# Shared experts ahead of the routed ones, routed rows added into the output by accumulating scatters

**Trace summary.** One profiled execution on the slowest core, in us unless ns is written; L12 is line 12 of the kernel. 1 busy time (PEld: TensorE's weight loads), 2 busy tenths in 40 slices (PEclk: granted clock), 3 DMA queues, 4 the chain that ended last, 5 costly groups with the idle time before them and its releaser, 6 DMA issues.

```text
span 2856.8 us, 56178 instructions
## 1 busy us (share of the span) xinstructions
PE 2147.6 (75%) x13415; PEld 1360.4 (48%) x13416; DVE 1641.4 (57%) x4004; ACT 888.4 (31%) x1823; POOL 1463.3 (51%) x1596
## 2 busy tenths in 40 slices
PE   7416766767777666767588708699999999988887
PEld 7402433433333333333466602376767767655554
DVE  8663444443334444443588799456566666657666
ACT  8360101111010000100377600254544545533333
POOL 1227777777777777777244400233333333256665
PEclk9998888889887778888655555799999999999999
DMA  6077888887778888887244420565565555578887
GB/s 214 25 250 249 253 268 265 261 259 235 223 221 267 282 285 281 277 288 244 89 162 160 171 95 0 198 197 187 194 199 193 187 195 195 180 234 264 267 255 240
DMA packets 238023, 607.62 MB, mean 213 GB/s; under 512 B 31664, under 2 KB 50992, under 8 KB 233264
## 3 DMA queue, kind: packets, MB, share of 16 engines
q0 software_dynamic: 104960, 344.02, 39.1%
q1 hardware_dynamic: 96608, 193.88, 19.5%
q10 hardware_dynamic: 36432, 69.48, 6.8%
HBM read 471.98 MB, written 135.27 MB: 213 GB/s over the span
## 4 chain that ended last, share of the span: by engine, by line
PE 43%; issue 15%; DVE 15%; DMA 12%; POOL 9%; DVEq 3%; ACT 2%; POOLq 1%; ACTq 0%; SPq 0%; PEldq 0%
PE bank L1451 10%; PE bank L1469 10%; DMA arena<-ytab,idx 8%; PE bank L1325 7%; PE bank L1341 5%; POOL arena L531 4%; PE bank L1438 4%; DMA arena<-btab,idx 3%; DVE arena L1072 2%; POOL arena L624 2%; POOL r L552 2%; PE bank L1290 2%; PE bank L1509 1%; DVE sel L749 1%; PE bank L1429 1%
## 5 line engine op out<-in xcount | busy, mean ns | idle before, releaser
L531 POOL DMA_INDIRECT arena<-ytab,idx x896 | 870.0, 971 | 367.8 <-issue 175.4
L1325 PE MATMUL bank<-arena,sel 128*128 x1792 | 543.1, 436 | 310.3 <-POOLq L535 265.9
L1325 PEld LDWEIGHTS bank<-arena,sel 128*128 x1792 | 186.1, 104 | 642.5 <-issue 573.8
L747 DVE COPY idx<-src_i x448 | 86.0, 192 | 669.9 <-PE bank L1325 606.1
L1451 PE MATMUL bank<-big 128*128 128x256 f16 (+1 forms) x3792 | 437.6, 273 | 13.6 <-issue 12.3
L1451 PEld LDWEIGHTS bank<-big 128*128 128x128 f16 x3792 | 370.0, 98 | 91.2 <-issue 21.0
L1469 PE MATMUL bank<-big 128*128 128x512 f16 x1296 | 297.4, 379 | 0.5 <-DVE big L1007 0.5
L1147 ACT ACTIVATE agg_ts<-bank 128x512 f32<-128x512 f32 x49 | 29.3, 597 | 825.2 <-PE bank L1334 825.2
L595 POOL DMA_INDIRECT big<-xntab,idx x220 | 211.1, 959 | 125.7 <-POOL idx L591 89.1
L591 POOL COPY idx<-wraw 128x2 int32 (+1 forms) x110 | 20.2, 183 | 489.6 <-DVE big L997 331.2
L624 POOL DMA_INDIRECT arena<-btab,idx x196 | 202.1, 1031 | 119.2 <-DVE arena L1072 64.4
(11 more groups left out here) (248 smaller groups left out, 2796.2 us busy)
## 6 DMA issues: line engine op xcount, KB each, us to landing
btab<-big ACTq DMA_DIRECT2D x108, 512.0 KB, 4.6
wraw<-in_w SPq DMA_DIRECT2D x72, 512.0 KB, 6.9
wtab<-wspl SPq DMA_DIRECT2D x18, 1024.0 KB, 5.2
big<-wtab SPq DMA_DIRECT2D x18, 1024.0 KB, 5.0
arena<-ytab,idx POOLq DMA_INDIRECT x896, 3.8
big<-in_x SPq DMA_DIRECT2D x7, 1792.0 KB, 18.5
ytab<-arena SPq DMA_DIRECT2D x49, 256.0 KB, 2.0
yself<-ytab ACTq DMA_DIRECT2D x49, 256.0 KB
```

What stands on the lines that cost most here:

```text
L531: pool.indirect_dma_start(rows[:, k, :], None, ytab, bass.IndirectOffsetOnAxis(ap=idx[:, k:k + 1], axis=0)).then_inc(s_gather[q], 16)
L1325: mm = nc.tensor.matmul(agg_b[par][:, :], w, rows_flat[:, bass.ds(slot * (2 * D) + (2 * q + part) * D, D)], start=False, stop=False)
```

**Timings so far.**

| what | value |
|---|---|
| median of 3 runs | 2844.28 us |
| span of the profiled execution | 2856.8 us |
| TensorE matmul busy | 2147.6 us (75%) |
| VectorE busy | 1641.4 us (57%) |
| ScalarE busy | 888.4 us (31%) |
| GpSimd busy | 1463.3 us (51%) |
| DMA, mean over the span | 213 GB/s, 607.62 MB |

**Reference program.**

```python
def _mlp(x, w1, b1, w2, b2):
    return jax.nn.gelu(x @ w1 + b1, approximate=False) @ w2 + b2   # 512 -> 256 -> 512
gate_probs = jax.nn.softmax(x @ gate_w.T, axis=-1)
top_v, top_i = jax.lax.top_k(gate_probs, TOP_K)                    # 4 of 16
top_v = jax.nn.softmax(top_v, axis=-1)
combine = jnp.einsum('tk,tke->te', top_v, jax.nn.one_hot(top_i, E, dtype=x.dtype))
for e in range(E):
    routed = routed + combine[:, e:e + 1] * _mlp(x, re_w1[e], re_b1[e], re_w2[e], re_b2[e])
for j in range(SHARED):
    shared = shared + _mlp(x, se_w1[j], se_b1[j], se_w2[j], se_b2[j])
shared = shared / SHARED
return (routed + shared).reshape(b, s, h)
# around it: x = x + ffn(layernorm(x))
```

**Patch.** The shared stage runs first and stores residual plus shared result straight into the output; its weights are taken from where they were split on chip and are not stored to `wtab`. The four weights of a row are spread over 16 columns that are stored beside its normalized row (`xntab` is now 528 floats wide), so that the gather of a row brings them along. In the routed stage VectorE copies the weight column of the block's expert (`take_weight`), ScalarE multiplies the results by it (`weigh`), and GpSimd adds them into the output with indirect DMAs that accumulate (`scatter`), each block's after the block before has landed. Gathers are issued three blocks ahead. Empty slots point at 256 rows of zeros past the end, one for each slot. The table `btab` and the gathers from it are gone. The core of the diff:

```diff
-    xntab = nc.dram_tensor("xntab", [NP, 2 * D], F16, kind="Internal").ap()
-    wtab = nc.dram_tensor("wtab", [NE, P, 4 * WL], F16, kind="Internal").ap()
-    btab = nc.dram_tensor("btab", [ROUTED_SB * SB, D], F32, kind="Internal").ap()
+    xntab = nc.dram_tensor("xntab", [NP + SB, XR], F32, kind="Internal").ap()
+    wtab = nc.dram_tensor("wtab", [EXPERTS, P, 4 * WL], F16, kind="Internal").ap()
...
+            sp.wait_ge(s_comb, 1)
+            sp.dma_start(xntab[0:NP, D:XR].rearrange("(t p) e -> p t e", p=P), comb).then_inc(s_cst, 16)
+            def store_base(t, q):
+                sp.wait_ge(s_base, t + 1)
                 sp.dma_start(xt(out, t), acc[:, q, :]).then_inc(s_ost[q], 16)
...
             pool.wait_ge(s_tok, 1)
-            pool.wait_ge(s_atab, 1)
+            pool.wait_ge(s_cst, 16)
...
+            def scatter(b, j, first=False):
+                pool.tensor_copy(idx_out[:, j, :], tok_i[:, bass.ds(2 * b, 2)]).then_inc(s_io, 1)
+                pool.wait_ge(s_io, b + 1)
+                pool.sem_inc(s_go, 1)
+                pool.wait_ge(s_yw, 2 * b + 2)
+                pool.sem_inc(s_go, 1)
+                if not first:
+                    pool.wait_ge(s_sc[1 - j], 16 * (b + j))
+                    pool.sem_inc(s_go, 1)
+                for q in range(2):
+                    pool.indirect_dma_start(out, bass.IndirectOffsetOnAxis(ap=idx_out[:, j, q:q + 1], axis=0), y_s[:, j, q, :], None,
+                                            compute_op=ALU.add).then_inc(s_sc[j], 16)
...
             gather(0, 0, False)
             gather(1, 1, False)
+            gather(2, 0, True)
+            for q in range(2):
+                pool.wait_ge(s_ost[q], 16 * ((T + 1 - q) // 2))
+            pool.sem_inc(s_go, 1)
+            for j in range(2):
+                gather(j + AHEAD, 1 - j, True)
+                scatter(j, j, j == 0)
             with pool.Fori(1, pairs) as h:
                 for j in range(2):
-                    gather(2 * h + j, j, True)
+                    gather(2 * h + j + AHEAD, 1 - j, True)
+                    scatter(2 * h + j, j)
...
-            def gather4(t, j, wait):
...
-                for k in range(TOP):
...
-                    pool.indirect_dma_start(yk[:, j, k, :], None, btab, bass.IndirectOffsetOnAxis(ap=idx4[:, j, k:k + 1], axis=0)).then_inc(s_yk[j], 16)
...
+            def take_weight(b, j, wait=True):
+                e = dve.value_load(eb_i[0:1, bass.ds(b, 1)], min_val=0, max_val=EXPERTS - 1)
+                for q in range(2):
+                    dve.wait_ge(s_xg[j][q], 8 * (b - j) + 16)
+                if wait:
+                    dve.wait_ge(s_yw, 2 * b - 6)
+                nc.vector.tensor_copy(w_slot[:, bass.ds(b % 4, 1), :].rearrange("p a q -> p (a q)").unsqueeze(2), xg[:, j, :, bass.ds(e + D, 1)]).then_inc(s_xw, 1)
...
             def results(b, j, wait):
...
-                    dve.wait_ge(s_bst[j], 8 * (b - j))
+                    dve.wait_ge(s_sc[j], 16 * (b - j))
...
             def step(b, j, wait):
                 for m in range(KH):
                     hidden(b, m)
                     low_x(b + 1, m)
+                take_weight(b + 2, j, wait)
                 for q in range(2):
                     take_rows(b + 2, j, q)
                 results(b, j, wait)
...
-            def choices(s, q):
...
-                for k in range(TOP):
...
-                    V.scalar_tensor_tensor(acc[:, q, :], yk[:, q, k, :], wk[:, bass.ds(t, 1), k:k + 1].rearrange("p a k -> p (a k)"), acc[:, q, :],
-                                           ALU.mult, ALU.add).then_inc(s_yused, 1)
...
-            def store_y(b, j):
-                act.wait_ge(s_y, 2 * b + 4)
-                act.dma_start(btab[bass.ds(b * SB, SB), :].rearrange("(q p) d -> p q d", q=2), y_s[:, j, :, :]).then_inc(s_bst[j], 16)
+            def weigh(b, j):
+                act.wait_ge(s_xw, b + 1)
+                for q in range(2):
+                    act.wait_ge(s_y, 2 * b + q + 1)
+                    nc.scalar.activation(y_s[:, j, q, :].unsqueeze(1), y_s[:, j, q, :].unsqueeze(1), ACT.Copy,
+                                         scale=w_slot[:, bass.ds(b % 4, 1), q:q + 1].rearrange("p a q -> p (a q)")).then_inc(s_yw, 1)
...
                     nc.scalar.activation(hh[:, m, :], g_s[:, m, :], ACT.Copy, scale=scale_h).then_inc(s_hhi, 1)
                     if m == 0 and not first:
-                        store_y(b - 1, 1 - j)
+                        weigh(b - 1, 1 - j)
```

More of the change, by code:

```diff
@@ L48 @@
 WL = KD * HID
+XR = D + EXPERTS
+AHEAD = 3
 MAX_FROM, SPLIT_FROM = 2, 29
@@ L164, in gnn_ffn @@
         start_i = sb("start_i", [1, EXPERTS + 3], I32)
-        eb_i = sb("eb_i", [1, ROUTED_SB], I32)
+        eb_i = sb("eb_i", [1, ROUTED_SB + 2], I32)
+        w_slot = sb("w_slot", [P, 4, 2], F32)
         big16 = big[:, :].bitcast(F16)
@@ L272, in gnn_ffn @@
         s_xin = sem("s_xin")
+        s_xw = sem("s_xw")
+        s_io = sem("s_io")
+        s_yw = sem("s_yw")
+        s_sc = [sem(f"s_sc{j}") for j in range(2)]
+        s_comb = sem("s_comb")
+        s_cst = sem("s_cst")
+        s_zero = sem("s_zero")
         s_spare = sem("s_spare")
@@ L393, in _ @@
                 load_raw(j, j)
-            with sp.Fori(0, NE // 2 - 1) as i:
+            with sp.Fori(0, EXPERTS // 2) as i:
                 for j in range(2):
@@ L398, in _ @@
                     load_raw(2 * i + j + 2, j)
-            for j in range(2):
-                sp.wait_ge(s_wlo, NE - 1 + j)
-                sp.dma_start(wtab[NE - 2 + j], wspl[:, j, :]).then_inc(s_wst[j], 16)
             sp.wait_ge(s_hmv, 1)
@@ L424, in _ @@
                 store_rows(t, t % 2)
[L426 to L429, removed]
+            sp.wait_ge(s_zero, 1)
+            for tab, none in ((xntab, zeros), (out, zeros[:, 0:D])):
+                sp.dma_start(tab[NP:NP + SB, :].rearrange("(q p) d -> p q d", p=P), none.unsqueeze(1).to_broadcast([P, 2, none.shape[1]])).then_inc(s_spare, 16)
+            sp.wait_ge(s_spare, 32)
             for j in range(2):
@@ L432, in _ @@
                 sp.wait_ge(s_xnst[j], 16 * ((T + 1 - j) // 2))
-                sp.wait_ge(s_wst[j], 16 * (NE // 2))
-            sp.sem_inc(s_atab, 1)
+                sp.wait_ge(s_wst[j], 16 * (EXPERTS // 2))
             sp.wait_ge(s_tok, 1)
-            for j in range(2):
-                sp.dma_start(wsb[:, j, :], wtab[j]).then_inc(s_wl[j], 16)
-            sp.dma_start(b2r[:, :, :], b2[0:EXPERTS].unsqueeze(0).to_broadcast([P, EXPERTS, D])).then_inc(s_b2, 16)
             def load_xs(s, w, nq):
-                sp.dma_start(xs[:, w, 0:nq, :], xntab[bass.ds(s * SB, nq * P), :].rearrange("(q p) d -> p q d", q=nq)).then_inc(s_xs[w], 16)
+                sp.dma_start(xs[:, w, 0:nq, :].bitcast(F32), xntab[bass.ds(s * SB, nq * P), 0:D].rearrange("(q p) d -> p q d", q=nq)).then_inc(s_xs[w], 16)
             def load_x1(t, q):
@@ L451, in _ @@
                 load_x1(w, w)
[L452 to L460, removed]
+            for j in range(2):
+                sp.dma_start(wsb[:, j, :], wtab[j]).then_inc(s_wl[j], 16)
+            sp.dma_start(b2r[:, :, :], b2[0:EXPERTS].unsqueeze(0).to_broadcast([P, EXPERTS, D])).then_inc(s_b2, 16)
+            sp.wait_ge(s_comb, 1)
+            sp.dma_start(xntab[0:NP, D:XR].rearrange("(t p) e -> p t e", p=P), comb).then_inc(s_cst, 16)
+            def store_base(t, q):
+                sp.wait_ge(s_base, t + 1)
                 sp.dma_start(xt(out, t), acc[:, q, :]).then_inc(s_ost[q], 16)
@@ L467, in refill @@
                     load_xs(s + 1, w, xs_nq)
-                for q in range(x1_nq):
-                    sp.wait_ge(s_base, 2 * s + q + 1)
-                    load_x1(2 * s + q, q)
                 for q in range(2):
-                    store_out(2 * s - 2 + q, q)
+                    store_base(2 * s - 2 + q, q)
+                    if q < x1_nq:
+                        load_x1(2 * s + q, q)
             with sp.Fori(1, SHARED_SB // 2) as h:
@@ L479, in _ @@
             refill(SHARED_SB - 1, 1, 0, 1)
-            store_out(T - 1, 0)
+            store_base(T - 1, 0)
+            with sp.Fori(1, EXPERTS // 2) as i:
+                for j in range(2):
+                    done = sp.value_load(start_i[0:1, bass.ds(2 * i + j - 1, 1)], min_val=1, max_val=ROUTED_SB)
+                    sp.wait_ge(s_l2, done)
+                    sp.dma_start(wsb[:, j, :], wtab[bass.ds(2 * i + j, 1)].rearrange("e p n -> p (e n)")).then_inc(s_wl[j], 16)
             for j in range(2):
@@ L599, in _ @@
             gather(1, 1, False)
+            gather(2, 0, True)
+            for q in range(2):
+                pool.wait_ge(s_ost[q], 16 * ((T + 1 - q) // 2))
+            pool.sem_inc(s_go, 1)
+            for j in range(2):
+                gather(j + AHEAD, 1 - j, True)
+                scatter(j, j, j == 0)
             with pool.Fori(1, pairs) as h:
                 for j in range(2):
-                    gather(2 * h + j, j, True)
```

(141 more changed lines are left out.)

154 lines of the change are left out of this document (21 added, 133 removed).

**Effect.** The kernel now needs 7.2% more time.

The changed kernel takes 3053.18 us (median of 4 runs, 3051.87 to 3056.55) against 2847.07 us before: ratio 1.0721, 95% interval 1.0703 to 1.0739. It is 206 us slower.

What follows compares the result with a forecast made beforehand. Both touched stages were taken to wait for TensorE, the routed one about 6.3 us per superblock. Saving, longer tail and weighing summed as 2844 - 55 + 8 + 97 = 2894 us; predicted 2890 us, range 2820 to 2985 us.

Steps and rivals of the forecast that it cites:

- Direction: Whole kernel: slower by over 0.5% at chance 0.68, within 0.5% at 0.12, faster by over 0.5% at 0.2.
- The shared stage: Stage after the routed one before the change: without result gathers and additions it runs at TensorE's 305 us, saving some 55 us.
- The longer tail: End of the kernel: weighing, a scatter and its landing give back about 8 us.
- GpSimd's share: Routed stage: index copy, gather and scatter of two each take GpSimd 6.5 us per superblock, plus its waits.
- ScalarE's weighing: Routed stage, between first conversion and second Gelu: two tiles add about 0.9 us per superblock to TensorE's path, 97 us.
- The wait for landings: Routed stage: each scatter waits until the one before landed; over some 5.5 us, the period passes 7.2 us.
- The other side: Routed stage: weighing mostly hides, GpSimd's 6.5 us sets the period, about 2819 us; faster by over 0.5% had chance 0.2.

**Why the prediction was wrong.**

**The main cause.** The routed stage grew from 697 to 955 us, because GpSimd now paces it; the shared stage gave back 60 us. In each of the 108 blocks it issues two gathers and two accumulating scatters, with two small index copies, 8.4 us one after the other where nothing disturbs it, against 6.3 us a block before, when TensorE paced it. The accumulation is the largest single piece: a scatter instruction of 128 rows takes 1.63 us on GpSimd with the addition and 0.99 us without it. With scatters that overwrite and everything else left alone the kernel took 2898.1 us in place of 3053.2 us, and GpSimd's period in an undisturbed block fell from 8.4 to 7.05 us. At most about 45 us goes to the wait for the landing of the scatter before: with odd blocks added into a second table, so that this wait was gone, the kernel took 3010.9 us. The DMA engines were busier in that run than in the changed kernel (0.78 against 0.73) and it was faster, so their load isn't the limit.

The gains named below are taken from the ratios in the table. The kernel before took 2847.1 us beside the changed kernel and 2853.4 us beside the others, so these gains are 5 to 10 us larger than the differences of the times.

**Direction.** Slower was right. The predicted 2890 us and its range up to 2985 us were far too low: the slowdown forecast was 46 us and 206 us were measured.

**The shared stage.** The prediction said that it would run at its TensorE work, about 305 us, once the gathers of results and the weighted additions were gone. It took 298 us against 358 us, with TensorE busy 284 us of it, and the saving of 60 us is close to the 55 us forecast. That step held. In the kernel before TensorE also stood idle 6.3 us between the stages until the shared experts' weights were loaded; how much of the 60 us each of the removed parts gave, no run separates. The longer tail was put at 8 us: from TensorE's last matmul to the end it is 20 us where it was 8 us, so 12 us.

**GpSimd's share, the step that failed.** The prediction priced a scatter like a gather, 0.97 us each, and reached 6.5 us a block "plus its waits". So it put GpSimd below the 7.2 us that it expected of TensorE (6.3 + 0.9). The measured sum was 8.4 us, above it. The mis-sized term is the accumulating scatter: with its effect on the step behind it, each of the two costs 0.65 us more than an overwriting one, 1.3 us a block. The other 0.6 us between 6.5 and 8.4 us is there with overwriting scatters too, whose undisturbed period was 7.05 us. Of it 0.4 us is that 1.18 us passed before the first scatter where 0.81 us was taken, with three waits there in place of one, and the rest is small differences of single steps.

The Trainium skill says, in "DMA: Bandwidth & Descriptors", section "Anatomy of one DMA — SWDGE (gpsimd) path", that descriptor generation is a small, variable part of a DMA's fixed cost. The trace puts GpSimd's instruction for a scatter at 1.63 us, against 5.1 us until it has landed. If that instruction is the generation, it isn't small here, and the measurement decides; four such instructions follow one another in every block.

**ScalarE's weighing, the term that carried the sum.** The prediction put 0.9 us a block, 97 us in all, on TensorE's path for weighing two tiles between the first conversion and the second Gelu. The mechanism exists, but where another engine is slower the two do not add up: with only 8 of 512 columns weighed the kernel took 3051.3 us, no difference that can be told. Only after GpSimd was relieved (overwriting scatters and one index copy, 2879.0 us) did the same edit save 44 us (2835.2 us), about half the forecast for the part of the weighing that it leaves out. There TensorE idled 0.62 us a block behind the full weighing, where 0.9 us had been taken. The prediction's total of 2894 us rested on this term and not on GpSimd's.

**The wait for landings.** The prediction had each scatter wait until the one before has landed, and let that matter only for landings over 5.5 us. The landing of one scatter has a median of 5.1 us, but a block's two scatters are spaced 1.93 us apart and the next block's first followed the second by 6.1 us when nothing else held it, so this chain alone has a period of 8.0 us. It lay hidden just below GpSimd's 8.4 us: with one of the two index copies taken away from GpSimd the kernel gained only 46 us (3016.7 us) where 119 us were expected, since this wait took over.

**The other side.** The rival forecast of 2819 us had the weighing hide in ScalarE's idle time and GpSimd set the period at 6.5 us a block. The weighing did hide, as long as GpSimd was the slower; the price of 6.5 us was wrong: the undisturbed period was 8.4 us, and still 7.0 to 7.1 us without the addition.

| what was changed in the changed kernel | time | ratio to the kernel before | period of a routed block |
|---|---|---|---|
| nothing | 3053.2 us | 1.0721 | 8.68 us |
| hardly any weighing | 3051.3 us | 1.069 | 8.68 us |
| no wait for the scatter just before | 3010.9 us | 1.0555 | 8.25 us |
| one index copy fewer | 3016.7 us | 1.0559 | 8.30 us |
| scatters overwrite | 2898.1 us | 1.0152 | 7.27 us |
| scatters overwrite, one index copy fewer | 2879.0 us | 1.0088 | 7.11 us |
| the same, hardly any weighing | 2835.2 us | 0.9933 | 6.66 us |

The period is the mean from the first scatter of the first block to the first scatter of the last in each trace. The kernel before has 6.3 us (684.9 us from its first to its last pair of gathers, 109 steps). That leaves 1.0 us a block which overwriting scatters don't give back. Extra GpSimd work and weighing are part of it; the last row of the table still lies 0.4 us above.

**What to carry to other kernels.**

When work moves to an engine, write out that engine's whole sequence for one iteration, gaps included, and compare that total with the period before; terms on different engines that overlap are a maximum, not a sum. An accumulating indirect DMA must be priced on the issuing engine and by its landing, not like the gather beside it. Let one engine issue both the scatters and the gathers that feed the next iterations only if it has room for both: in the changed kernel VectorE, and TensorE behind it, waited for late gathers. A gap that a profile puts down to no wait can still hold one: compare it with the end of each thing that the program waits for there.

The Trainium skill, "DMA: Bandwidth & Descriptors", section "SWDGE vs HWDGE vs iDMA", has per-element accumulation during a DMA only for DMAs issued from GpSimd. By that, the scatters can't be moved to another engine's queue; no run here tried it.

**What the runs showed that was not expected.**

The addition makes the scatter's instruction longer on GpSimd itself: 1.63 us against 0.99 us for the same 128 rows of 2 KB, on all 216 of them (1.58 to 1.85 us against 0.98 to 1.24 us). What GpSimd does in the extra 0.64 us, no run shows. It also takes about 2.6 us more of the DMA engines' time per block (5.9 us against 3.2 us); the share of busy DMA time in the routed stage is 0.73 with it, and was 0.60 in the kernel before.

The copy that follows a pair of accumulating scatters is recorded at 0.78 us, after an overwriting pair at 0.25 us, and its record begins before the scatter's record ends (2528.09 against 2526.91 + 1.75). So starts, not durations, give GpSimd's cost here: 4.7 us from a block's first scatter to its next gather with the addition, 3.4 us without it.

Once GpSimd had room, the weighing held it up as well: with overwriting scatters and one index copy fewer, a scatter started 1.02 us (median) after the weighing ended, in 80 of 83 blocks within 1.01 to 1.05 us. The timeline shows that gap as one without a wait.
